# Attention staged by quads of heads, and a mixture of experts that computes only the chosen experts in 72 blocks of 512 rows

## The diff under test

Attention: the stack of a row is stored, loaded and used in two quads of heads. The maxima are spread one to a slot over all 64 slots; the maxima of the first quad are turned, split and sent in slot 34 of the row before, those of the second quad in slot 2 of the row itself. The q and k projections of the row after next move from slots 37 to 50 to slots 9 to 22.

Last stage: it becomes three stages. A routing stage picks the two experts of each token in 16 steps of 1024 tokens, works out a place for each choice, scatters the normalised rows to HBM with 256 indirect DMAs (one per tile of 128 tokens and choice), and writes a table of block start and block expert. A block stage runs 72 blocks of 512 rows; for each it loads the rows, transposes them, copies the expert's weights on chip (128x1156 float32), runs one pass of up, SiLU and down, adds the output bias by four matmuls of contraction 1, and stores. Then the combining stage of the first expert bank is used again, with 256 indirect gathers. The semaphores of the new stages are cleared before each.

```diff
+        QROWS = QUAD * TPB
         GROUPS = SLOTS // 2
-        NORM_SLOT = 35
-        QK_SLOTS = (37, 39, 40, 49, 50)
+        NORM_SLOT = 8
+        QK_SLOTS = (9, 11, 12, 21, 22)
...
             if b < LAST:
                 at[1][0].append(("v",))
             if b > 0:
+                at[2][0].append(("tops", 1))
                 for s, u in zip((4, 5, 6), (("out", 1), ("heads",), ("proj",))):
                     at[s][0].append(u)
             at[36][0].append(("out", 0))
...
             if b < LAST:
-                span = END_MAXES - LAG
-                for k in range(span):
-                    now = MAXES[k * len(MAXES) // span:(k + 1) * len(MAXES) // span]
-                    s = LAG + k
-                    at[s][1].extend(now)
-                at[END_MAXES][0].append(("tops",))
+                at[QUAD_SLOTS + 2][0].append(("tops", 0))
+                for s in range(SLOTS):
+                    at[s][1].append(MAXES[s])
             return at
...
+            def load(r, k, quad, first=False):
+                if not first:
+                    sp.wait_ge(s_stack, stacked(r, quad - 1))
+                    go()
+                heads = slice(quad * QUAD * HD, (quad + 1) * QUAD * HD)
+                for n, dst in enumerate((qs[k], ks[k])):
+                    for t, term in enumerate(TERMS):
+                        src = part_rows[n, heads, term[n], :].rearrange("(h d) t -> d h t", d=HD)
+                        sp.dma_start(dst[t * HD:(t + 1) * HD, quad * QUAD:(quad + 1) * QUAD, :], src).then_inc(s_stack, 16)
+            def maxima(r, k, quad, first=False):
+                rows = slice(quad * QROWS, (quad + 1) * QROWS)
+                sp.wait_ge(s_neg, (r * HQ + quad) * 4 + 4)
+                sp.dma_start(max_rows[:, quad * QROWS * P:(quad + 1) * QROWS * P].rearrange("j (u q) -> u j q", q=P),
+                             negp[rows]).then_inc(s_mst, 16)
+                sp.wait_ge(s_mst, (r * HQ + quad) * 16 + 16)
+                go()
+                if not first:
+                    sp.wait_ge(s_mld, (r * HQ + quad) * 16)
+                    go()
+                src = max_rows[:, quad * QROWS * P:(quad + 1) * QROWS * P].rearrange("j (h q) -> j h q", h=QUAD)
+                sp.dma_start(qs[k][KQ:KQ + 3, quad * QUAD:(quad + 1) * QUAD, :], src).then_inc(s_mld, 16)
+            def stacked(r, quad):
+                return r * 384 + 192 * (quad + 1)
+            def both(r):
+                store(r, 0)
+                sp.wait_ge(s_pst, r * 32 + 16)
+                go()
                 store(r, 1)
+                sp.wait_ge(s_pst, r * 32 + 32)
+                go()
+            def row(b, k, more):
                 if more:
+                    sp.wait_ge(s_score, b * SLOTS)
+                    go()
+                    load(b + 1, 1 - k, 1)
+                maxima(b, k, 1)
+                if more == 2:
+                    sp.wait_ge(s_stack, stacked(b + 1, 1))
+                    go()
+                    both(b + 2)
+                    sp.wait_ge(s_score, b * SLOTS + QUAD_SLOTS)
+                    go()
+                    load(b + 2, k, 0)
+                if more:
+                    maxima(b + 1, 1 - k, 0)
+            both(0)
+            load(0, 0, 0, True)
+            load(0, 0, 1)
+            sp.wait_ge(s_stack, stacked(0, 1))
+            both(1)
+            load(1, 1, 0)
+            maxima(0, 0, 0, True)
...
                     dve.wait_ge(s_free[1], u)
-                    nc.vector.tensor_tensor(top[:, 0:HEADS * TPB], tops[:, 0, :], tops[:, 1, :],
-                                            ALU.max).then_inc(s_top, 1)
-                    st = Steps(s_neg, r * 4)
+                    nc.vector.tensor_tensor(top[:, cols], tops[:, 0, cols], tops[:, 1, cols], ALU.max).then_inc(s_top, 1)
+                    st = Steps(s_neg, no * 4)
                     dve.wait_ge(s_ready, u * 2 + 2)
                     if reused:
-                        dve.wait_ge(s_mst, r * 16)
-                    nc.vector.tensor_scalar(neg[:], work[0:HEADS * TPB, 0:P], -1.0, None,
-                                            ALU.mult).then_inc(s_free[0], 1)
...
+                elif kind == "max" and use[1] % QUAD == 0 and use[2] == 0 and 0 in halves:
+                    pe.wait_ge(s_stack, r * 384 + 192 * (use[1] // QUAD + 1))
                 elif kind == "tops":
-                    pe.wait_ge(s_top, r + 1)
+                    pe.wait_ge(s_top, r * HQ + (use[1] + 1))
                     pe.wait_ge(s_free[0], u)
                     nc.tensor.transpose(work[:, 0:P], top[:], g.ident[:]).then_inc(s_ready, 2)
...
-                    if s == 0:
-                        pe.wait_ge(s_mld, b * 16 + 16)
+                    if s % QUAD_SLOTS == 0:
+                        pe.wait_ge(s_mld, (b * HQ + quad) * 16 + 16)
                     if reused:
                         pe.wait_ge(s_exp, b * SLOTS + s - 1)
...
+def clear(nc, semaphores):
...
+def combine_phase(nc, g, slots_y, h_out, name, stats):
...
+RT = 8
+STEPS = TILES // RT
+ROOM = TOK + CW
+NBLK = TOK * K2 // CW + E2
+OFF_DOWN = FF
+OFF_BIAS = FF + FT * DM
+OFF_OUT = OFF_BIAS + FT
+PACK = OFF_OUT + DM
+def setup_moe(nc, ctx, g):
+    sb = lambda name, shape, dt=F32: ctx.enter_context(nc.sbuf_tensor("g_" + name, shape, dt))
+    g.h = sb("h_moe", [P, TILES, DM])
...
+def moe_route_phase(nc, g, h_in, rows_x, w):
...
+        def _(sp):
+            for dst, src in ((wg[:], w["wg"]), (rows[0:1, 0:E2], w["bg"]), (tri_f[:], w["upto"]), (iota[:], w["iota"])):
+                sp.dma_start(dst, src).then_inc(s_load, 16)
+            def load(c, k):
+                sp.dma_start(g.h[:, bass.ds(c * RT, RT), :],
+                             h_in[bass.ds(c * RW, RW), :].rearrange("(j p) d -> p j d", p=P)).then_inc(s_h[k], 16)
+            load(0, 0)
+            load(1, 1)
+            with sp.Fori(0, HALVES - 1) as i:
+                for k in range(2):
+                    sp.wait_ge(s_h[k], i * 16 + 16)
+                    load(i * 2 + (k + 2), k)
+            sp.wait_ge(s_const, 1)
+            for e in range(E2):
+                sp.dma_start(chunk(rows_x, E2 * ROOM + e * CW), zeros[:]).then_inc(s_zero, 16)
+            sp.wait_ge(s_tab, 1)
+            for e in range(E2):
+                row = sp.value_load(tail[0:1, e:e + 1], min_val=0, max_val=E2 * ROOM - CW)
+                sp.dma_start(chunk(rows_x, row), zeros[:]).then_inc(s_zero, 16)
+            sp.wait_ge(s_zero, 2 * E2 * 16)
...
+            def scatter(c, k):
+                pool.wait_ge(s_slots, c + 1)
+                pool.sem_inc(s_pool, 1)
+                for j in range(RT):
+                    for n in range(K2):
+                        nc.gpsimd.indirect_dma_start(
+                            rows_x, bass.IndirectOffsetOnAxis(ap=slots[:, k, n, j:j + 1], axis=0), xn[:, k, j, :], None,
+                            bounds_check=E2 * ROOM - 1, oob_is_err=False).then_inc(s_scat[k], 16)
+            with pool.Fori(0, HALVES) as i:
+                for k in range(2):
+                    scatter(i * 2 + k, k)
+            for k in range(2):
+                pool.wait_ge(s_scat[k], HALVES * SCATTERS)
...
+            def norm(c, k, reused):
+                dve.wait_ge(s_h[k], (c - k) * 8 + 16)
+                if reused:
+                    dve.wait_ge(s_scat[k], (c - k) * (SCATTERS // 2))
+                    dve.wait_ge(s_turn, c - 1)
+                for j in range(RT):
+                    tile = c * RT + j
+                    ins = nc.vector.tensor_scalar(xn[:, k, j, :], g.h[:, bass.ds(tile, 1), :].rearrange("p o d -> p (o d)"),
+                                                  g.mean[:, bass.ds(tile, 1)], g.rstd[:, bass.ds(tile, 1)],
+                                                  ALU.subtract, ALU.mult)
+                ins.then_inc(s_xn, 1)
...
+            def slot(c, k, reused):
+                st = Steps(s_s, c * S + 4)
+                dve.wait_ge(s_count, c + 1)
+                cnt = counts[:, 0:E2 * RT].rearrange("p (e j) -> p e j", e=E2)
+                for n in range(K2):
+                    st.link(dve, nc.vector.tensor_tensor(flag[:], cnt, hot[:, n].rearrange("p j e -> p e j"), ALU.mult))
+                    st.link(dve, nc.vector.tensor_reduce(place[:, n, bass.ds(c * RT, RT)], flag[:].rearrange("p e j -> p j e"), AX_X, ALU.add))
+                now = bass.ds(c * RT, RT)
+                st.link(dve, nc.vector.tensor_scalar(slot_f[:], rank[:, :, now], -float(ROOM), float(E2 * ROOM - 1), ALU.mult,
+                                                     ALU.add))
+                if reused:
+                    dve.wait_ge(s_scat[k], (c - k) * (SCATTERS // 2))
+                st.link(dve, nc.vector.tensor_tensor(slots[:, k], place[:, :, now], slot_f[:], ALU.add))
+                dve.sem_inc(s_slots, 1)
+            def step(c, k, seen_, more):
+                choose(c)
+                prefix(c)
+                if more:
```

(163 more changed lines are left out.)

454 lines of the change are left out of this document (219 added, 235 removed).

## The computation

```python
h = tok_embed(bytes)                                     # 16 x 1024 tokens, 128 features
h = h + attention(layernorm(h))                          # 8 heads of 16, rotary, full softmax over 1024
h = h + capacity_routed_banks(layernorm(h))              # 2 banks of 8 experts, top 1, and a shared layer
h = h + multi_scale_mamba(layernorm(h))
h = h + moe(layernorm(h))

def attention(x):                                        # per batch row
    q, k, v = split(x @ Wqkv.T + bqkv); q, k = rope(q), rope(k)
    a = softmax(einsum('bhqd,bhkd->bhqk', q, k) * 16 ** -0.5)
    return einsum('bhqk,bhkd->bhqd', a, v) @ Wproj.T + bproj

def moe(x):                                              # 8 experts, 128 -> 512 -> 128, top 2 of 8
    w, idx = top_k(x @ Wg + bg, 2); w = softmax(w)
    h = silu(einsum('bsh,ehf->ebsf', x, W1) + b1)
    y = einsum('ebsf,efh->ebsh', h, W2) + b2
    comb = einsum('bske,bsk->ebs', one_hot(idx, 8), w)
    return einsum('ebsh,ebs->bsh', y, comb)
```

## Where the time went without the edit

| what | value |
|---|---|
| median of 3 runs | 11359.76 us |
| the profiled execution's own time | 11348.86 us |
| its span | 11347.1 us |
| TensorE busy | 8812.6 us (78%) |
| VectorE busy | 5923.2 us (52%) |
| ScalarE busy | 5463.1 us (48%) |
| GpSimd busy | 3397.9 us (30%) |
| last stage: first load of its tokens issued, to the end | 9280.36 to 11347 us |
| its first transposes begin | 9293.86 us |
| attention: exponentials (64 to a row) between 1400 and 2400 us | 413 |

### Its profile

The page is one execution under the profiler, slowest core; times in us unless marked ns, Lnnn a source line. Parts: engine busy times, 40 slices in busy tenths (PEclk is TensorE's granted clock), DMA queues, the critical chain, the costliest instruction groups (busy, mean ns, idle before and its releaser), DMA issues. The chain is left out here.

```text
span 11347.1 us, 139191 instructions
## 1 busy us (share of the span) xinstructions
PE 8812.6 (78%) x45074; PEld 5500.2 (48%) x45281; DVE 5923.2 (52%) x8912; ACT 5463.1 (48%) x9730; POOL 3397.9 (30%) x2514
## 2 busy tenths in 40 slices
PE   5578888888899850577777777777777769999999
PEld 4422222222377640455555555555555546666666
DVE  2266666666322123577777777777777752222222
ACT  1124444444511210577777676776777753333333
POOL 7611001111044025344444444444444420000000
PEclk6579999999866985788888888888888889999999
DMA  2221222211100222000000000000000000000000
GB/s 87 56 36 25 35 32 35 35 31 25 19 23 7 67 63 79 1 5 5 5 5 5 5 5 5 5 5 5 5 5 5 3 20 10 7 9 7 8 8 8
DMA packets 211249, 227.32 MB, mean 20 GB/s; under 512 B 29193, under 2 KB 163505, under 8 KB 210248
## 3 DMA queue, kind: packets, MB, share of 16 engines
q1 hardware_dynamic: 182008, 169.50, 7.0%
q0 software_dynamic: 28672, 50.72, 1.6%
HBM read 139.32 MB, written 88.87 MB: 20 GB/s over the span
## 5 line engine op out<-in xcount | busy, mean ns | idle before, releaser
L1855 ACT ACTIVATE m_weighed<-m_stage,m_ct 128x256 f32<-128x256 f32 x3584 | 1452.9, 470 | 790.0 <-PE m_stage L2116 782.1
L593 ACT ACTIVATE a_pt<-a_score 128x1024 f32<-128x1024 f32 x1024 | 1036.3, 1023 | 1333.5 <-PE a_score L770 1330.2
L2010 DVE TENSOR_TENSOR_SCAN m_hb<-m_da,m_u 128x1024 f32<-128x1024 f32 x640 | 1463.2, 2286 | 195.6 <-PE m_stage L2116 178.1
L656 DVE TENSOR_REDUCE a_tops<-a_work 128x1 f32<-128x512 f32 x2048 | 1279.5, 683 | 431.2 <-PE a_work L743 415.6
L2131 PE MATMUL m_y<-g_ident,m_weighed 128*128 128x128 f32 x7168 | 1143.2, 291 | 337.1 <-ACT m_weighed L1855 336.8
L2116 PE MATMUL m_stage<-g_ident,m_hb 128*128 128x128 f32 x7168 | 1181.9, 302 | 216.6 <-ACT m_weighed L1855 168.1
L1986 DVE TENSOR_TENSOR m_u<-m_work,m_dtx 128x1024 f32<-128x1024 f32 x896 | 1103.0, 1231 | 462.5 <-PE m_work L2144 339.4
L1874 ACT ACTIVATE m_da<-m_dt,m_decay 128x511 f32<-128x511 f32 (+2 forms) x2048 | 1188.4, 660 | 88.7 <-POOL m_dtx L1701 88.7
L2131 PEld LDWEIGHTS m_y<-g_ident,m_weighed 128*128 128x128 f32 x7168 | 906.5, 151 | 633.6 <-ACT m_weighed L1855 403.5
L2116 PEld LDWEIGHTS m_stage<-g_ident,m_hb 128*128 128x128 f32 x7168 | 937.1, 156 | 428.9 <-ACT m_weighed L1855 328.2
L2386 DVE SCALAR_TENSOR_TENSOR t_h<-t_down,t_comb,t_h 128x128 f32<-128x128 f32 x1024 | 288.3, 344 | 1573.0 <-PE t_down L2442 1573.0
(11 more groups left out here) (291 smaller groups left out, 12037.3 us busy)
## 6 DMA issues: line engine op xcount, KB each, us to landing
part_rows<-a_parts SPq DMA_DIRECT2D x32, 768.0 KB, 4.1
a_qs<-part_rows SPq DMA_DIRECT2D x96, 256.0 KB, 8.8
a_ks<-part_rows SPq DMA_DIRECT2D x96, 256.0 KB, 8.7
slots_x<-e_zeros SPq DMA_DIRECT2D x20, 512.0 KB, 4.8
x_rows<-slots_x SPq DMA_DIRECT2D x16, 640.0 KB
slots_y<-x_outs SPq DMA_DIRECT2D x16, 640.0 KB, 4.5
first_layer_out<-g_h SPq DMA_DIRECT2D x16, 512.0 KB, 3.3
m_hl<-first_layer_out SPq DMA_DIRECT2D x16, 512.0 KB, 4.0
```

The source lines that it names most:

```text
L593: nc.scalar.activation(pt[:, s % RING, :], score[s % 2][:], ACT.Exp, scale=HD ** -0.5).then_inc(s_exp, 1)
L656: ins = nc.vector.tensor_reduce(tops[:, c, col:col + 1], work[:, cols], AX_X, ALU.max)
L1855: ins = nc.scalar.activation(weighed[:, i, cut], stage[bank][:, cut], ACT.Copy, scale=ct[s][:, (t0 + t) // P, q:q + 1])
L2010: ins = nc.vector.tensor_tensor_scan(hb[:, r, d, :], da[:, DA_AT[u], d, :], ups[:], 0.0, ALU.mult, ALU.add)
```

## Measured

Change in run time: -5.6%.

The changed kernel takes 10724.95 us (median of 4 runs, 10720.9 to 10734.45); in the same series the kernel before took 11356.83 us. The ratio is 0.9441, 95% interval 0.9425 to 0.9458: 632 us less. The forecast was 10440 us, 920 us less, so 288 us of the gain did not come.

The account below looks back on a forecast made before the run. TensorE was taken to bound the old last stage, with attention waiting for the stack. Last stages 456 + 654 + 335 = 1445 us instead of 2067; 11360 - 620 - 300 (attention) = 10440 us, range 10240 to 10680 us.

Parts of the forecast that it names:

- The serial price of routing: Last stages: 256 scatters took 320 us, step pauses 96 us, start and tables 40 us; 256 gathers with start and store 335 us.
- A block's bias matmuls: Block stage: four transposes and four bias matmuls, priced like down matmuls, under 1 us for either; 8.8 us a block.
- The exposed handoff: Block stage: the down part waits for the last SiLU, but the next block's transposes cover that.
- the wait for the stack: Attention: TensorE sits waiting for the stack in 35 us and more of a 155 us row; loading by quads removes this.
- the low stretch: Attention row outside the maxima, 35 us and more at clock 0.71; 15 to 20 us of work at full clock stays.
- Spreading the maxima: Attention: fills the slots that had no maxima; with quad loading a row takes 133 us, gaining 300 us over 14 rows.
- Unchanged stages: Routed banks and mamba between attention and the last stage: forecast change of 0 us.

## Looking back

### Why the forecast had the direction and missed the size

**The main cause of the measured outcome.** The old last stage ran 32 chunks of 512 tokens through all 8 experts, 256 passes with 7.5 us of matmuls each; the new one runs 72 passes of 10.49 us, for 451 us of routing and 327 us of combining beside them. With this part alone the kernel took 10845.77 us, 505 us less than before; in the trace the stage fell from 2066.7 to 1555.9 us. The attention part alone took 11219.5 us, 132 us less. Together 632 us were measured, 920 us had been forecast. By the traces the missing gain lies in three terms: attention fell by 147 us and not by 300, the blocks with their load took 780 us and not 654, and stages whose code did not change grew by 31 us; routing and combining were 13 us shorter than forecast.

**The serial price of routing held.** The step was: 256 scatters and 256 gathers at 1.25 us each, one after the other, with a pause in each of 16 steps and 40 us for start and tables. Routing took 451 us against 456, combining 327 against 335. A scatter took 1.28 us and a gather 1.25 us, and the pauses before 15 of the steps 5.9 us each, where 6 us had been estimated. The closeness of the sum owes a little to chance: the scatters took 7 us more, and start, tables and pauses 12 us less. The price was carried by rows of the same operation in an earlier stage of the same kernel.

**A block's bias matmuls were mis-sized.** The forecast took 8.8 us a block; it was 10.49 us. The step was: "four bias matmuls of the down matmul's shape class, which the 16 down matmuls at 3.73 us price at under 1 us". They took 2.4 us a block (6.0 us for the whole down part, of which 16 matmuls at 0.224 us are 3.6). A group of four down matmuls and one bias matmul lasts 1.50 us, where five matmuls at 0.224 us would last 1.12 us and four 0.90 us. The bias matmul contracts over one row, its neighbours over 128, and that is what costs: with 128 rows of ones against a bias padded with zeros the same group lasted 1.12 us, a block 8.94 instead of 10.49 us, and the kernel 10607.32 instead of 10724.95 us. So about 1.5 of the 1.7 us by which a block exceeded the forecast are the one-row contraction. The loss of 0.38 us a group (1.50 less 1.12) falls in equal parts on the bias matmul (0.41 instead of 0.22 us) and on the four matmuls behind it (1.09 instead of 0.90 us), so it reads as a price of near 0.19 us for each change of the contraction.

The 8.8 us were also below their own terms: 7.5 us of up and down matmuls and twice 0.93 us (four matmuls at 3.73/16 us) make 9.4 us. That a block without the one-row contraction took 8.95 us, near 8.8, is partly luck, since its four up matmuls took 3.43 us and its 16 down matmuls 3.6 us, 0.5 us less than the 7.5 us together.

In the trace of the kernel after, the mamba stage bears on whether the change costs or the short contraction itself (start us, us, engine, line, tiles):

```profile
5142.48 0.60 PE L2191 MATMUL m_y<-g_ident,m_weighed 128*128 128x128 f32 x4
5143.01 1.10 PE L2147 MATMUL m_stage<-g_ident,m_bc_f 64*128 64x64 f32 x8
5144.04 0.66 PE L2191 MATMUL m_y<-g_ident,m_weighed 128*128 128x128 f32 x4
```

Eight records in a row that contract over 64 rows take 1.03 us, 0.13 us each, near the 0.11 us of a record over 128 rows; the two records that make a one-row bias matmul take 0.21 us each. That points to the change and not to the short contraction. It is no proof, since these records have 64 rows and 64 columns; no kernel here has two one-row matmuls in a row.

The price stood in the trace of before, in the timeline of the routed experts, which end every group in the same way (same columns; two records are one matmul):

```profile
3764.88 1.13 PE L1289 MATMUL x_down<-x_w_down,x_hid 128*128 128x128 f32 x8 [0.65 <-ACT x_hid L1230]
3765.94 0.48 PE L1290 MATMUL x_down<-x_b_down,x_ones 1*128 1x128 f32 x2
3766.35 1.16 PE L1289 MATMUL x_down<-x_w_down,x_hid 128*128 128x128 f32 x8
```

The lengths of the records overlap, but the distances of the starts show it: 1.06 us for four down matmuls and 0.41 us for the bias matmul (3765.94 to 3766.35 us), where the forecast took 0.23 us. The Trainium skill, "TensorEngine Tiling (Array Packing)", section "Key Properties", says that changing the tiling mode, not just the tile, drains TensorE. The trace agrees if a contraction of one row counts as another mode: near 0.19 us is lost at each change and none where the contraction stays at 128. That the loss is a drain no run here shows.

**The exposed handoff was nearly covered.** The step was that the next block's transposes cover the wait for the last SiLU. They cover all but 0.34 us a block, 24 us in all, which the forecast had at nothing.

**Attention: the wait was found, the row was mis-sized.** The step was: 155 us a row before, 133 us after, since the wait for the stack goes and only 15 to 20 us of work at full clock stay of the low stretch. The loads of the maxima in the traces lie 153.1 us apart before and 143.8 us after, over 14 rows: 9 us, not 22. The waits that it named did go: between 700 and 2800 us TensorE's 65.7 us for the stacked keys, 25.3 us for the maxima and 34 of 61 us without a visible cause, 9 us a row. But that is all that went. TensorE's recorded busy time in that stretch, taken for a row of 153.1 and of 143.8 us, is 130 us before and 130 us after, at a mean granted clock of 0.92 and 0.93; a row of 133 us would have left it 3 us of idle time, where 14 us were left. The step that failed is thus that the work of the low stretch would run at full clock and that no wait would take the old one's place.

The clock still falls to about half at the start of every second row, behind a pause of 5.1 to 5.7 us, and from the middle of the output projection on, which alternates contractions of 128 and 1 row: 0.83 us for a pair at full clock, 1.45 us at half. With that projection's bias padded to 128 rows the kernel took 10628.76 us, and attention alone ended 77.5 us earlier, 4.8 us a row. So this switch and the lower clock beside it account for 5 of the missing 13 us a row.

For the rest there is a reading of the trace, not an experiment. The waits for VectorE moved instead of going: 72.3 us for single maxima and 15.7 us for the reduced ones before, 45.4 us for the reduced ones and 40.7 us for the normalised rows after. The last, 2.9 us in every row, comes with the change, which normalises in slot 8 what TensorE turns in slot 9; before, it was slots 35 and 37. Beyond that, a slot with one maximum takes 1.655 us (two in 3.31 us), 106 us for 64 slots, and the projections and transposes stand beside them.

**Spreading the maxima gave about a third of attention's gain.** The step was that it fills the slots that had none. With quads kept and up to two maxima in a slot again, attention ended at 2986.4 us instead of 2930.4 to 2942.4 us, and the kernel took 10744.29 us, 19 us more with overlapping intervals, so in the whole kernel's time the part is not shown. The other 91 us of attention belong to the loading by quads and the moved projections together.

**Unchanged stages grew by 31 us, which the forecast had at zero.** The routed banks and mamba took 6203.0 us before and 6233.6 us after; 6233.9 us with the attention part alone and 6193.6 us with the last stage alone, so the attention part brings it. How much depends on its details: 6209.5 us with the maxima lumped and 6215.6 us with the projection's bias padded. The stage just behind attention, before and then after:

```profile
3077.40:3712.70 635.30, 599.18 (x2624) 433.42 (x2624) 161.78 (x708) 108.24 (x163) 249.71 (x265) 0.68 0.05 15
```

```profile
2930.40:3575.60 645.20, 608.61 (x2624) 439.34 (x2624) 161.67 (x708) 108.57 (x163) 249.77 (x266) 0.67 0.05 15
```

The same 2624 matmul records are busy for 608.61 us instead of 599.18 us at a granted clock of 0.67 instead of 0.68, and the stage is 10 us longer. Most of the rest is in mamba: from the first store of the stage ahead of it to the first load of the last stage it is 5103.7 us before and 5123.8 us after. Each of these figures comes from one profiled execution, and why the clock differs was not tested.

### What to carry to other kernels

Price a new matmul from a row where it stands between the same neighbours, and from the distances of the starts, not from its output's shape: a contraction of one row between contractions of 128 cost 0.41 us instead of 0.22 us and slowed the matmuls behind it too, and padding it with zeros made this kernel 118 us faster at one place and 96 us at another. When a wait goes, size what is left of its stretch at the clock that the stretch has, and compare the forecast with the engine's busy time: here it left 3 us of idle time in a row of 133 us. When work moves to another slot, leave its producer time: one slot between normalising and turning cost 2.9 us a row. A serial price of an operation taken from another stage of the same kernel (1.25 us for an indirect DMA) held within 3%.

### What the runs showed of the hardware that was not expected

A one-row contraction between contractions over 128 rows costs 0.38 us, which reads as near 0.19 us for each change, in float32 with 128 columns, at full clock. Shortening such a stretch in attention also raised the mean granted clock between 700 and 2800 us from 0.93 to 0.96. And stages whose code is the same took 6193.6 to 6233.9 us, depending on the attention ahead of them.
